# Three layers with the residual kept feature-major, and norms by matrix products, Ln and Exp

**Profiler page.** One profiled execution on the slowest core, in us unless ns is written; L12 is line 12 of the kernel. 1 busy time (PEld: TensorE's weight loads), 2 busy tenths in 40 slices (PEclk: granted clock), 3 DMA queues, 4 the chain that ended last, 5 costly groups with the idle time before them and its releaser, 6 DMA issues.

```text
span 347.1 us, 5938 instructions
## 1 busy us (share of the span) xinstructions
PE 214.5 (62%) x2241; PEld 129.5 (37%) x2243; DVE 238.2 (69%) x654; ACT 145.8 (42%) x331; POOL 87.3 (25%) x124
## 2 busy tenths in 40 slices
PE   2786976859874886637758857996642341224442
PEld 2644654444333665323445634442321220111221
DVE  5573348897659598696895955446679495785675
ACT  2064891133641221003043334477577554556652
POOL 8320009332211002152320001214052134052330
PEclk9995555555999576567685855597655555555555
DMA  8992000000000000000000000000000000000001
GB/s 268 462 318 76 2 1 2 2 3 0 1 0 0 2 0 0 3 0 2 2 2 2 5 0 2 1 0 0 0 0 1 2 0 1 0 1 0 0 0 60
DMA packets 3515, 10.58 MB, mean 30 GB/s; under 512 B 496, under 2 KB 2560, under 8 KB 3200
## 3 DMA queue, kind: packets, MB, share of 16 engines
q1 hardware_dynamic: 3168, 9.90, 7.9%
q10 hardware_dynamic: 288, 0.30, 0.3%
q0 software_dynamic: 32, 0.02, 0.0%
HBM read 9.69 MB, written 0.52 MB: 29 GB/s over the span
## 4 chain that ended last, share of the span: by engine, by line
DVE 18%; PE 14%; ACT 11%; issue 5%; POOL 3%; DVEq 0%; ACTq 0%
ACT w L618 3%; PE psA L1389 3%; ACT w3c L606 2%; PE psA L1245 2%; PE psD L1245 2%; PE psF L1296 2%; ACT pT L726 1%; DVE xn L1006 1%; DVE vbd L1202 1%; DVE mx L1145 1%; ACT w L601 1%; DVE smax L1052 1%; PE psA L1384 1%; ACT kbd L689 1%; POOL rms L497 1%
## 5 line engine op out<-in xcount | busy, mean ns | idle before, releaser
L495 POOL TENSOR_SCALAR veps<-mv 128x4 f32<-128x4 f32 x16 | 3.8, 235 | 129.3 <-DVE mv L770 129.3
L641 ACT ACTIVATE pr<-sub 128x512 f32<-128x512 f32 x16 | 9.9, 626 | 42.3 <-DVE sub L1056 42.3
L618 ACT ACTIVATE w<-vbd,const,afac 128x128 f32<-128x128 f32 x40 | 16.4, 483 | 9.8 <-DVE afac L1000 9.8
L518 POOL TENSOR_SCALAR w<-w,winv 128x768 f32<-128x768 f32 (+5 forms) x17 | 13.3, 800 | 27.2 <-DVE winv L941 27.2
L1389 PE MATMUL psA<-kbd,w 128*128 128x512 f32 x32 | 17.3, 693 | 0.0
L1482 PE MATMUL psD<-identb,kbd 128*128 128x128 bf16 x32 | 4.9, 308 | 19.6 <-DVE kbd L1227 19.6
L497 POOL TENSOR_TENSOR rstd<-veps,const 128x4 f32<-128x4 f32 x16 | 16.3, 1020 | 1.3
L505 POOL TENSOR_TENSOR xm<-xs,modB 128x512 f32<-128x512 f32 x10 | 10.9, 1094 | 21.4 <-DVE xs L1035 21.4
L1245 PE MATMUL psA<-const,xn 128*128 128x128 f32 x40 | 9.7, 388 | 10.2 <-DVE xn L779 10.2
L1085 DVE SCALAR_TENSOR_TENSOR qT<-psA,cols,raw 128x512 f32<-128x512 f32 x8 | 6.0, 750 | 14.5 <-PE psA L1389 7.8
L1245 PE MATMUL psA<-const,pr 128*128 128x128 f32 x48 | 11.8, 394 | 5.4 <-DVE pr L1181 3.9
(11 more groups left out here) (271 smaller groups left out, 650.2 us busy)
## 6 DMA issues: line engine op xcount, KB each, us to landing
w<-w_in SPq DMA_DIRECT2D x1, 4672.0 KB, 21.8
w<-w_in SPq DMA_DIRECT2D x1, 1152.0 KB, 9.7
w<-w_in SPq DMA_DIRECT2D x2, 384.0 KB, 6.0
w<-w_in SPq DMA_DIRECT2D x1, 768.0 KB, 6.9
rows<-rows_in SPq DMA_DIRECT2D x1, 768.0 KB, 24.7
X<-x_in SPq DMA_DIRECT2D x2, 256.0 KB, 4.4
out<-X SPq DMA_DIRECT2D x2, 256.0 KB, 2.3
arows<-arows_in SPq DMA_DIRECT2D x1, 504.0 KB, 23.6
```

Source lines behind the costliest of these rows:

```text
L518: nc.gpsimd.tensor_scalar(w3[:, at:at + n], w3[:, at:at + n], winv[:, w:w + 1], ROUND, ALU.mult, ALU.add)\
L618: last = nc.scalar.activation(zr3[3 * c + slot][:, t * P:(t + 1) * P], z3[3 * c + slot][:, t * P:(t + 1) * P], ACT.Identity, bias=C("round ...
```

**Timings so far.**

| | before |
|---|---|
| time, median of 3 | 350.29 us (349.54 to 352.67) |
| span of the profiled execution | 347.1 us, 5938 instructions |
| TensorE busy | 214.5 us (62%) |
| VectorE busy | 238.2 us (69%) |
| ScalarE busy | 145.8 us (42%) |
| GpSimd busy | 87.3 us (25%) |
| statistics of norms, L767 | 12.1 us for 56, 278 ns each |
| table loads of ScalarE, 20 to 230 us | 9.0 us for 7, 1283 ns each |

**Computes.**

```python
def _layernorm(x, g, b):                       # layers 0, 1 (eps 1e-5); layer 2 without g, b (eps 1e-6)
    mu = mean(x, -1); var = mean(square(x - mu), -1)
    return (x - mu) * rsqrt(var + EPS) * g + b
# layers 0 and 2: attention and MLP
x = x + gt_a * attention(_layernorm(x) * (1 + sc_a) + sh_a)
x = x + gt_m * (gelu(_modulated_norm(x) @ W1 + b1) @ W2 + b2)
# layer 1: linear attention, with a second norm on its output y
q, k, v = xn @ Wq + bq, xn @ Wk + bk, xn @ Wv + bv
y = softmax(q) @ (softmax_over_tokens(k)^T @ v)
x = x + gate * (silu(_layernorm(y) * (1 + scale) + shift) @ out_W + out_b)
# layer 3: a gated recurrence and an MLP, all products with ternary weights; its own norms
```

**Change tried.** The host hands x over transposed, and X lies feature-major until layer 3. A norm centres by a product with I - 1/128 into PSUM, squares on ScalarE, sums the squares over the features with a product with ones (the sum then stands on every partition), and takes (sum/128 + eps)^(-1/2) as Exp(-0.5 Ln(.)). VectorE multiplies this by the scale and then by the centred values. The gated branch is not transposed back: the centring product of the next norm accumulates X and the gated branch in PSUM, and GpSimd adds it to X beside that. A step "turn" makes X token-major ahead of layer 3. In layer 1 the bias rows enter by one-row products, Silu replaces Tanh with a product, and y comes out feature-major, over a copy by ScalarE. ScalarE loads its function tables by explicit calls. MERGE is a new interleaving of the new steps.

```diff
-    return ([("norm", n), ("apply", n), ("shift", s), ("qk", use), ...
-            [("out", use), ("branch", r), ("add", r), ("norm", n + 1), ("table", use), ("apply", n + 1), ...
+    return ([("cen", n), ("var", n), ("shift", m), ("qk", use), ...
+            [("out", use), ("branch", r), ("cen", n + 1), ("var", n + 1), ("table", 3 * use), ("shift", m + 1),
+RESIDUAL = {1: 0, 2: 1, 4: 2, 5: 3}
...
 # GpSimd
+                if step == "cen" and k in RESIDUAL:
+                    pool.wait_ge(S("xc_ready"), nth("xc_ready", k, c))
+                    nc.gpsimd.tensor_tensor(xflat(c), xflat(c), gated[c][:], ALU.add).then_inc(S("x_updated"), 1)
 # ScalarE
+            def table(name):
+                if loaded[0] != name:
+                    nc.scalar.preload_act_table_set(SETS[name])
+                    loaded[0] = name
...
+                elif step == "cen":
+                    act.wait_ge(S("xc_ready"), nth("xc_ready", k, c))
+                    nc.scalar.activation(sq[c], bB(c), ACT.Square).then_inc(S("sq_ready"), 1)
+                elif step == "var":
+                    table("lnexp")
+                    act.wait_ge(S("var_ready"), nth("var_ready", k, c))
+                    nc.scalar.activation(rs[c][:], bD(c), ACT.Ln, bias=C("eps5" if k < 4 else "eps6"), scale=1.0 / P).then_inc(S("ln_done"), 1)
+                    act.wait_ge(S("ln_done"), nth("rs_ready", k, c))
+                    nc.scalar.activation(rs[c][:], rs[c][:], ACT.Exp, scale=-0.5).then_inc(S("rs_ready"), 1)
 # VectorE
-                    V.tensor_tensor(seqs(xs[c][:]), seqs((bB if k == 2 else bA)(c)), over_tokens(modA[:, k, :], c), ALU.mult)\
-                     .then_inc(S("scaled"), 1)
+                    dve.wait_ge(S("rs_ready"), nth("rs_ready", n, c))
+                    v = done(V.tensor_tensor(seqs(xs[c][:]), seqs(rs[c][:]), over_tokens(modA[:, k, :], c), ALU.mult))
+                    after(v)
+                    V.tensor_tensor(xs[c][:], bB(c), xs[c][:], ALU.mult).then_inc(S("scaled"), 1)
-                elif step == "add":
-                    dve.wait_ge(S("gatedT_ready"), nth("gatedT_ready", k, c))
-                    V.tensor_tensor(X[c][:], X[c][:], tiled((bB if k == 2 else bD)(c)), ALU.add).then_inc(S("x_updated"), 1)
 # TensorE
-                elif step == "apply":
-                    pe.wait_ge(S("xn_ready"), nth("xn_ready", k, c))
-                    transposes((bB if k == 3 else bA)(c), lambda t: xn[c][:, t, :]).then_inc(S("xnT_ready"), 1)
+                elif step == "cen":
...
+                        r = RESIDUAL[k]
+                        if r:
+                            pe.wait_ge(S("x_updated"), nth("x_updated", r - 1, c))
+                        mm(bB(c), C("center"), xflat(c), start=True, stop=False)
+                        pe.wait_ge(S("gated"), nth("gated", r, c))
+                        mm(bB(c), C("center"), gated[c][:], start=False, stop=True).then_inc(S("xc_ready"), 1)
+                elif step == "var":
+                    pe.wait_ge(S("sq_ready"), nth("sq_ready", k, c))
+                    mm(bD(c), C("ones"), sq[c], start=True, stop=True).then_inc(S("var_ready"), 1)
+                elif step == "turn":
+                    pe.wait_ge(S("x_updated"), nth("x_updated", 3, c))
+                    pe.wait_ge(S("gated"), nth("gated", 4, c))
+                    for t in range(TILES):
+                        one = slice(t * P, (t + 1) * P)
+                        mm(bB(c)[:, one], xflat(c)[:, one], ident, start=True, stop=False)
+                        last = mm(bB(c)[:, one], gated[c][:, one], ident, start=False, stop=True)
+                    last.then_inc(S("turned"), 1)
...
-    arrays = dict(x_in=a["x"].reshape(NTOK, P), ...
+    arrays = dict(x_in=a["x"].reshape(NTOK, P).T, ...
```

More of the change, by code:

```diff
@@ L96 @@
 _at = 0
-for _n, _w in [("ident", P), ("causal", P), ("hmask", GH), ("vones", GH), ("cmask", P), ("ones", P),
+for _n, _w in [("ident", P), ("causal", P), ("hmask", GH), ("vones", GH), ("cmask", P), ("ones", P), ("center", P), ("eps5", 1), ("eps6", 1),
                ("zero", 1), ("half", 1), ("round", 1), ("minushalf", 8), ("inv_n", len(TERN))]:
@@ L160, in attention_steps @@
 def attention_steps(use):
-    n, s, r, k = 4 * use, 3 * use, 3 * use, HG * use
-    return ([("norm", n), ("apply", n), ("shift", s), ("qk", use), ("v", use), ("scores", k), ("scores", k + 1)] +
+    n, m, r, k = 4 * use, 3 * use, 3 * use, HG * use
+    return ([("cen", n), ("var", n), ("shift", m), ("qk", use), ("v", use), ("scores", k), ("scores", k + 1)] +
             [step for g in range(HG) for step in [("probs", k + g), ("pv", k + g)] + [("scores", k + g + 2)] * (g + 2 < HG)] +
-            [("out", use), ("branch", r), ("add", r), ("norm", n + 1), ("table", use), ("apply", n + 1), ("shift", s + 1),
-             ("hid", use), ("table", 2 + use), ("branch", r + 1), ("add", r + 1)])
+            [("out", use), ("branch", r), ("cen", n + 1), ("var", n + 1), ("table", 3 * use), ("shift", m + 1),
+             ("hid", use), ("table", 3 * use + 1), ("branch", r + 1)])
@@ L168 @@
 STEPS = (attention_steps(0) +
-         [("norm", 2), ("apply", 2), ("k1", 0), ("q1", 0), ("v1", 0), ("k1norm", 0), ("q1norm", 0)] +
+         [("cen", 2), ("var", 2), ("affine", 0), ("k1", 0), ("q1", 0), ("v1", 0), ("k1norm", 0), ("q1norm", 0)] +
          [("ctx", s) for s in range(PER)] +
-         [("y1", 0), ("norm", 3), ("apply", 3), ("shift", 2), ("branch", 2), ("add", 2)] +
+         [("y1", 0), ("cen", 3), ("var", 3), ("table", 2), ("shift", 2), ("branch", 2)] +
          attention_steps(1) +
[L173 to L176, removed]
+         [("turn", 0), ("norm", 0), ("mod", 0), ("weigh", 0), ("weigh", 1), ("lin", 0), ("weigh", 2), ("lin", 1), ("f", 0),
+          ("lin", 2), ("i", 0), ("g", 0), ("scan", 0), ("o", 0), ("lin", 3), ("add3", 0), ("norm", 1), ("mod", 1), ("weigh", 3),
+          ("lin", 4), ("up", 0), ("um", 0), ("up", 1), ("uq", 0), ("um", 1), ("up", 2), ("uq", 1), ("um", 2), ("up", 3),
+          ("uq", 2), ("um", 3), ("uq", 3), ("final", 0)])
@@ L193 @@
 ORDER = merged()
-SIGNALS = {"norm": ["norm_stats", "norm_rstd"], "apply": ["xn_ready", "xnT_ready"], "shift": ["scaled", "shifted"],
+SIGNALS = {"cen": ["xc_ready", "sq_ready"], "var": ["var_ready", "rs_ready"], "shift": ["scaled", "shifted"],
            "qk": ["q_ready", "k_ready", "q_sb", "k_sb", "kbd_pool", "kbd_dve"], "v": ["v_ready", "v_sb_act", "v_sb_dve"],
            "scores": ["s_ready", "centred", "probs"], "probs": ["probT_ready", "probT_sb"], "pv": ["pv_done"],
-           "out": ["o_norm", "oT_ready", "oT_sb"], "branch": ["branch_ready", "gated"], "add": ["gatedT_ready", "x_updated"],
+           "out": ["o_norm", "oT_ready", "oT_sb"], "branch": ["branch_ready", "gated"],
            "hid": ["hid_ready", "hid_sb"] * FC,
-           "k1": ["xm1", "k1_ready", "q1_ready", "v1_ready", "k1_centred", "k1_exp"], "q1": ["q1_centred", "q1_exp"],
+           "affine": ["scaled1", "xm1"], "k1": ["k1_ready", "q1_ready", "v1_ready", "k1_centred", "k1_exp"],
+           "q1": ["q1_centred", "q1_exp"],
            "v1": ["v1_sb"], "k1norm": ["k1_norm", "k1tok_ready", "k1tok_sb"], "q1norm": ["q1_norm", "q1T_ready", "q1T_sb"],
-           "ctx": ["ctx_ready", "ctx_sb"], "y1": ["y1_ready"],
+           "ctx": ["ctx_ready", "ctx_sb"], "y1": ["y1_ready", "y1_sb"],
+           "turn": ["turned", "x_tok"], "norm": ["norm_stats", "norm_rstd"],
            "mod": ["mx_ready", "ss_ready", "rms_ready"], "lin": ["zq_ready", "deq_ready", "qxT_ready", "qx_sb"],
@@ L206 @@
            "o": ["o_full", "ss_ready", "rms_ready", "afac_ready", "zr_ready"],
-           "up": ["gate_ready", "upper_ready", "gate_silu", "up_ready", "up_ss", "up_rms"],
+           "up": ["gate_ready", "upper_ready", "gate_silu", "up_ready", "up_ss", "up_rms"], "add3": ["x_mid"],
            "um": ["ufac_ready", "ur_ready"], "uq": ["uq_ready", "uqT_ready", "ux_sb", "down_done"], "final": ["x_final"]}
-MORE_SIGNALS = {("mod", 0): ["z_pool"], ("add3", 0): ["x_updated"], ("branch", 2): ["h1_silu", "h1_tanh"],
+MORE_SIGNALS = {("mod", 0): ["z_pool"], ("branch", 2): ["h1_silu"],
                 ("lin", 0): ["lin_ready", "hdeq_ready"], ("lin", 1): ["lin_ready"], ("lin", 2): ["lin_ready"],
-                ("lin", 3): ["lin_ready"], ("up", 1): ["uz_pool"], ("up", 3): ["uz_pool"]}
+                ("lin", 3): ["lin_ready"], ("up", 1): ["uz_pool"], ("up", 3): ["uz_pool"]} | {
+                ("cen", n): ["x_updated"] for n in RESIDUAL}
 def values():
@@ L324, in build @@
         on = xn
+        sq = [x[:].rearrange("p t n -> p (t n)") for x in xn]
         oT = kT
-        gated = qT
+        gated = per_half("gated", [P, N])
+        rs = per_half("rs", [P, N])
         hid = [k[:].rearrange("p (j a) h t -> p j (a h t)", j=FC) for k in kbd]
@@ L336, in build @@
         v1 = [pT[0], pT[2]]
-        qmax = per_half("qmax", [P, TILES * HEADS])
-        qsum = per_half("qsum", [P, TILES * HEADS])
```

(121 more changed lines are left out.)

88 lines of the change are left out of this document (35 added, 53 removed).

**After the run.** Change in run time: +2.5%.

The changed kernel takes 358.93 us (median of 4, 357.59 to 361.08) against 349.92 us for the kernel before on the same chip: ratio 1.025, 95% interval 1.0206 to 1.0293.

What follows compares the result with a forecast made beforehand. It took the bound to be two halves alternating through chains on in-order engines, VectorE busiest. Five shorter norm passages (15 us) and VectorE relief (about 5 us) gave 350 - 20 = 330 us, 315 to 346 in 8 of 10 cases.

Steps and rivals of the forecast that it cites:

- the sum: 20 to 232 us: 15 us saved in five norms on the path plus about 5 us from VectorE relief, 350 - 20 = 330 us.
- TensorE trades transposes for products: about even: TensorE, 20 to 232 us: 22 groups of four transposes (1.5 us each) for 32 wide products (0.76 us) and the final turn.
- VectorE is the busiest engine: In one stretch before the change: VectorE busy 32.61 us of 40, TensorE 27.71, ScalarE 7.03; relieving VectorE should add about 5 us.
- the forecast of 40: VectorE, 20 to 232 us: some 49 us of work goes, 8 us of wider products comes back; net loss about 40 us.
- The passage from a gated branch through the next norm: Gated branch's end to shifted norm: 9.6 us becomes about 6.6 with hand-overs, saving 3 us in each of five norms, 15 us.
- The rival named, table reloads on ScalarE's path: Halves alternate function tables; twenty more 1.28 us loads on the path cost 26 us, giving 356 us; chance of slower 0.11.
- The mechanism: Feature-major norms shorten five passages on the path (15 us) and relieve VectorE between the halves (about 5 us).

**Why the prediction was wrong.**

It forecast 330 us (315 to 346) and faster with a chance of 0.82; the time is 358.9 us, slower.

**The main cause was not in the sum at all: the turned product of y in layer 1.** To bring y out feature-major the change loads 128 columns of weights for every product of 32 columns, where the kernel before loaded 32 columns for 128. On TensorE y rose from 3.9 to 10.7 us, and the later half's y (6.87 us instead of 1.94, at a granted clock of 0.50 in both kernels) stands in front of the other half's norm. With that one product put back in the changed kernel the time was 349.95 us instead of 358.93, a ratio to the kernel before of 1.0071 (0.9998 to 1.0144) instead of 1.025: most of the loss, by an edit of a few lines. Put alone into the kernel before, it moved layer 2's first product by 9.2 us in the trace; the time was 355.42 us, with an interval (0.9977 to 1.0473) that by itself shows nothing. The Trainium skill, in "TensorE: Matmul & The Clock Gate", section "LDWEIGHTS (loading the stationary operand)", says that a weight load takes its time from its columns, not its rows. The trace agrees in kind: the loads of y have a median of 333 ns with 128 columns and 177 ns with 32, though not fourfold.

**"TensorE trades transposes for products: about even" was the failed step of the sum.** A wide f32 product was priced at the mean of one record, 0.76 us. It is two records: the 32 products of the norms take 4.0 + 3.1 + 10.7 + 9.6 + 14.9 = 42.3 us, 1.32 us each. The group of the kernel before from which the price was read showed it: its 12 records are 6 products by the code, busy for 8.0 us, 1.33 us each. The 22 groups of transposes, priced at four means, 1.5 us, overlap and were busy for 9.7 + 2.2 + 6.9 + 1.3 = 20.1 us, 0.91 us each. The turn ahead of layer 3 adds 7.8 us, the bias products 6.1 us and y 6.8 us. That makes 42.9 us; TensorE went up by 27.2 us, because products that the change left alone were busy for less (the 32 records of the MLP's second product 14.4 us instead of 17.3), at a granted clock of 0.694 over the span instead of 0.647. And not every term costs its size in time: making the twelve sums of squares bf16, 0.39 us each, gave no time (364.5 us).

**"VectorE is the busiest engine" was read as the bound.** Its work fell by 27.7 us; the forecast of 40 added means of overlapping instructions (56 statistics of 278 ns are 15.6 us, but were busy for 12.1). No gain from it shows in the time, while TensorE, which takes its steps in order, went from 157.6 to 174.5 us of the 212 us between 20 and 232 us.

**The passage from a gated branch through the next norm was forecast at 6.6 us in place of 9.6.** The half that goes ahead took 7.5 us: its two products are 1.12 us each, not 0.76, and the shift 1.29, not 1.05. But the passages wait in line: 10.1 us for the other half of the same norm, and 19.7 us for the one behind y (140.83 to 160.51 us).

**The rival named, table reloads on ScalarE's path, was real but smaller.** It put twenty more loads at 26 us and the time at 356 us. That number came near the measured one by luck: the changed kernel loads 20 tables where the kernel before loads 10. With the switches taken out it took 353.0 us, 5.9 us less (4.4 us by the ratios, 1.0125 for 1.025), while the same cut in the kernel before left it at 349.8 us: there the loads cost nothing that shows. On top of lighter products (y back, no bias products, the sums of squares in bf16) the cut brought 347.5 to 336.6 us.

**The mechanism is borne out in part.** With those lighter products and no table switches, the feature-major norms give 336.6 us, 3.4% below the kernel before (interval 2.8 to 4.0%). That lies inside the range forecast, but it is another kernel than the one forecast: it leaves out the nonlinearities and two biases, takes y's norm over the wrong axis and rounds the squares. It fits a gain that was spent on y first and the table loads next. How much the bias products took stays open: without them the time was 352.1 us (interval of the ratio 0.9908 to 1.0324), though layer 2 began 5.3 us earlier in the trace. Open too is why layer 2's attention takes 55.7 us to its first gated branch instead of 50.9; with y put back it was still 55.2.

**What to carry to other kernels.**

When a change turns the layout of a chain, price every product whose operands swap sides: small moving tiles against wide weights cost 3.5 times as much here (6.87 us against 1.94), and in an in-order queue that time falls on whatever stands behind. Read the count of a group before its mean: an f32 product that shows as two records costs nearly twice the mean (1.24 us for a mean of 0.71), and a series of overlapping instructions costs its busy time, not count times mean. And moving work from a busy engine to a half-idle one may be no gain if it passes through a third that is nearly full: TensorE was busy for 36 of 40 us in layer 1.

**What the runs showed of the hardware that was not expected.**

Less work on TensorE need not take less time. With the twelve sums in bf16 (0.39 us each instead of 1.24) the granted clock in the stretch from 60 to 100 us was 0.75 against 0.87 in the changed kernel, and TensorE's busy time from 20 to 232 us fell by only 2.9 us. The kernel with all the lighter products, whose sums are also in bf16, had 0.75 in that stretch too (0.84 without table switches); with y alone put back it was 0.87.

A switch of tables cost 1.28 us and no more: the Exp ahead of this load ends at 80.49 us, and the next ACTIVATE begins at 81.80 us.

```profile
79.86 0.63 ACT L637 ACTIVATE rs<-rs 128x512 f32<-128x512 f32 x1
80.51 1.28 ACT L573 ACT_TABLE_LOAD   x1
81.80 0.69 ACT L670 ACTIVATE kbd<-psB,cols 128x512 f32<-128x512 f32 x1
```

The Trainium skill, in "ScalarE: Activation LUTs", section "What ACT_TABLE_LOAD costs", gives the same 1283 ns and a drain of about 1380 ns with it; this trace shows the first and, around this load, not the second.
